# The seam between two halves of a masked stream: moments ahead of the next mask, and a last chunk in two pieces

## The edit

On DVE no chunk of the second half is masked in stage "start", which stands ahead of the moments, and four instead of three in stage "norm", which stands behind the normalised rows. On PE no chunk is multiplied in "start" and three instead of two in "gates", which stands behind the gates and the first key and query. The spare matmuls at the seam go from 5, 1, 3 to 1, 8, 3. Chunk 19 is masked in two instructions of one tile each, and PE waits for each piece by itself, as chunk 39 already was; the counts that PE waits for in the second half rise by one.

```diff
-PE_AHEAD = {"start": 1, "norm": 0, "gates": 2, "keys": 0, "values": 1, "first": 1, "pair0": 2, "pair1": 1, "pair2": 3,
+PE_AHEAD = {"start": 0, "norm": 0, "gates": 3, "keys": 0, "values": 1, "first": 1, "pair0": 2, "pair1": 1, "pair2": 3,
             "pair3": 8}
-DVE_AHEAD = {"start": 1, "norm": 3, "clip0": 0, "scan0": 1, "clip1": 0, "scan1": 0, "first": 1, "pair0": 2,
+DVE_AHEAD = {"start": 0, "norm": 4, "clip0": 0, "scan0": 1, "clip1": 0, "scan1": 0, "first": 1, "pair0": 2,
              "pair1": 1, "pair2": 3, "pair3": 4}

-WARM_SEAM = (5, 1, 3)
+WARM_SEAM = (1, 8, 3)

 # VectorE, mask_chunk(n)
-                    step = 1 if n == 2 * NCH - 1 else TC
+                    step = 1 if c == NCH - 1 else TC

 # TensorE, multiply_chunk(n)
-                pe.wait_ge(masked, n + 1)
+                pe.wait_ge(masked, n + 1 + half)
                 for i, (t, k) in enumerate(rows_of(c)):
-                    if i and n == 2 * NCH - 1:
-                        pe.wait_ge(masked, n + 2)
+                    if i and c == NCH - 1:
+                        pe.wait_ge(masked, n + 2 + half)
```

## What the kernel has to compute

```python
# x (64, 5000), weight (16, 5000, 128), mask (5000, 128)
W = weight * mask[None, :, :]
h = jnp.einsum('bg,egp->bep', x, W) + bias[None, :, :]
h = h + attention(layernorm(h))     # rms norm, gates, causal products
h = h + experts(layernorm(h))       # router, one expert for each row
```

## Where the time went without the edit

| what | before |
| --- | --- |
| time, median of 3 runs | 227.76 us (227.4 to 227.95) |
| profiled execution: its own time | 229.26 us |
| its span on the core | 227.2 us |
| mean granted clock of TensorE | 0.977 |
| busy: PE, DVE, ACT, POOL | 185.8, 173.3, 61.2, 42.3 us |
| chain that ended last, by engine | PE 43%, DVE 25%, DMA 16%, issue 6% |
| of it, masking on line 689 | 18% |

### Its profile

The page is one execution under the profiler, slowest core; times in us unless marked ns, Lnnn a source line. Parts: engine busy times, 40 slices in busy tenths (PEclk is TensorE's granted clock), DMA queues, the critical chain, the costliest instruction groups (busy, mean ns, idle before and its releaser), DMA issues.

```text
span 227.2 us, 3927 instructions
## 1 busy us (share of the span) xinstructions
PE 185.8 (82%) x1465; PEld 92.2 (41%) x1465; DVE 173.3 (76%) x281; ACT 61.2 (27%) x141; POOL 42.3 (19%) x69
## 2 busy tenths in 40 slices
PE   0079674679889999999989899999998696999980
PEld 0012111121212432345533136325787344999970
DVE  0447879999997999788999975697774774788730
ACT  1000000000001429721110002669521402766640
POOL 7970000000000110000000001010005250366651
PEclk9999799999999999999999999999999799999996
DMA  7899999999999999999989705960000012320000
GB/s 176 315 404 420 423 427 417 423 423 418 418 385 418 417 414 409 422 418 295 421 304 388 303 0 169 420 247 3 3 4 27 24 48 63 78 76 26 15 25 0
DMA packets 13006, 57.28 MB, mean 252 GB/s; under 512 B 2656, under 2 KB 5378, under 8 KB 7740
## 3 DMA queue, kind: packets, MB, share of 16 engines
q1 hardware_dynamic: 10964, 54.85, 61.6%
q0 software_dynamic: 1088, 2.12, 2.7%
q10 hardware_dynamic: 936, 0.08, 0.3%
HBM read 52.47 MB, written 5.02 MB: 253 GB/s over the span
## 4 chain that ended last, share of the span: by engine, by line
PE 43%; DVE 25%; DMA 16%; issue 6%; SPq 3%; ACT 2%; POOL 2%; DVEq 0%; POOLq 0%
DVE ring L689 18%; DMA ring<-in_w_main 9%; PE bank L1033 7%; PE bank L1277 6%; PE bank L1287 6%; DMA ring<-in_w_rest 5%; PE bank L1163 4%; PE bank L1084 3%; PE bank L1130 3%; PE bank L1170 2%; PE bank L1192 2%; PE bank L1210 2%; PE bank L1147 2%; PE bank L1140 2%; SPq L391 1%
## 5 line engine op out<-in xcount | busy, mean ns | idle before, releaser
L1033 PE MATMUL bank<-ring,xT 128*64 128x512 f32 (+1 forms) x320 | 82.4, 643 | 26.8 <-DVE ring L689 15.5
L689 DVE TENSOR_TENSOR ring<-ring,maskt 128x2048 f32<-128x2048 f32 (+1 forms) x39 | 85.3, 2230 | 9.7 <-DMA ring<-in_w_main 9.5
L1033 PEld LDWEIGHTS bank<-ring,xT 128*64 128x64 f32 (+1 forms) x320 | 21.3, 143 | 80.2 <-DVE ring L689 40.5
L560 ACT ACTIVATE hraw<-bank 128x512 f32<-128x512 f32 x2 | 1.2, 597 | 86.2 <-DVE stats L693 86.2
L516 POOL DMA_DIRECT2D h_rows<-hraw x4 | 2.4, 606 | 115.8 <-ACT hraw L560 115.8
L526 POOL DMA_INDIRECT out_tower<-kraw,ks x15 | 16.8, 1123 | 20.3 <-DVE kraw L1001 12.0
L652 ACT ACTIVATE cum<-bank,att 128x128 f32<-128x128 f32 x60 | 17.1, 368 | 8.4 <-PE bank L1277 8.3
L1277 PE MATMUL bank<-gl,att 128*128 128x128 f32 x120 | 16.2, 278 | 0.8 <-ACT gl L642 0.6
L1277 PEld LDWEIGHTS bank<-gl,att 128*128 128x128 f32 x120 | 14.6, 192 | 1.6 <-ACT gl L642 1.1
L509 POOL DMA_INDIRECT sorted_rows<-rows,slot_i x8 | 7.8, 970 | 28.9 <-DVE slot_i L775 27.1
L1041 PE MATMUL bank<-restart,ones_bf 128*128 128x512 bf16 x42 | 11.2, 417 | 0.0
(11 more groups left out here) (158 smaller groups left out, 220.7 us busy)
## 6 DMA issues: line engine op xcount, KB each, us to landing
ring<-in_w_main SPq DMA_DIRECT2D x38, 1024.0 KB, 13.0
sorted_rows<-zero_rows SPq DMA_DIRECT2D x4, 726.0 KB, 16.2
ring<-in_w1b SPq DMA_DIRECT2D x1, 2064.0 KB, 8.4
ring<-in_w SPq DMA_DIRECT2D x1, 2048.0 KB, 13.0
maskt<-in_m_main SPq DMA_DIRECT2D x3, 512.0 KB, 14.1
xT<-in_x_t SPq DMA_DIRECT2D x1, 1248.0 KB
ring<-in_w_main SPq DMA_DIRECT2D x2, 512.0 KB
ks<-sorted_rows SPq DMA_DIRECT2D x15, 66.0 KB, 1.8
```

Source lines behind the costliest of these rows:

```text
L689: nc.vector.tensor_tensor(v[:, r:r + step], v[:, r:r + step], m, ALU.mult).then_inc(masked, 1)
L1033: mm = nc.tensor.matmul(sums(half)[s * B:(s + 1) * B, :], xT[0:k, t, :], v[0:k, i, s * NU:(s + 1) * NU, :], start=(t == GT - 1), stop=(t = ...
```

## On the chip

New time over old: 1.0032, so close to no change.

The changed kernel takes 228.77 us (median of 22 runs, 227.98 to 229.94), the kernel before 227.90 us (22 runs, 227.35 to 229.44). The ratio is 1.0032, 95% interval 1.0018 to 1.0046: slower by 0.3%, or 0.4 to 1.05 us of 227.9.

What follows compares the result with a forecast made beforehand. The prediction took the chain through the seam and PE's chunks behind the first query as the bound: 1.6 us gained, about 1.8 lost, in sum 0.1 to 0.4 us more, so 228.0 us, 8 times in 10 within 226.8 to 228.7.

Steps and rivals of the forecast that it cites:

- within 0.3%: Whole kernel: the time stays within 0.3% of the kernel before; chance 0.57.
- slower by over 0.3%: Whole kernel: the time rises by more than 0.3%; chance 0.21.
- The moments will wait only for PE's end of chunk 19, and the split brings that end forward.: At the seam: PE starts chunk 19 near 68.0 instead of 68.57 us, ends near 69.95, and alone releases the moments.
- The moments start 1.6 us earlier.: At the seam: moments, normalised rows and gates come about 1.6 us earlier than the first trace's moments at 71.58 us.
- The third chunk costs 1.8 us on the chain.: Behind the first query: PE's chunk 20 adds about 1.8 us, as two chunks there take 3.59.
- VectorE's idle time ahead of the moments is covered by its later wait for PE's second query.: VectorE idles about 1.4 instead of 0.79 us; its clip's 0.7 us delay is mostly covered by a later 1.35 us wait.
- The way to the slower side that the prediction named: VectorE's 0.7 us comes out whole, the first scaled query ending later than PE's chunk; with more for the split, 228.6 us.
- Behind the second query the order is unchanged.: After PE's second query: the order of work stays as before, so no further gain or loss is added.

## Review

### Why the prediction was right about the path and short in the size

The prediction was 228.0 us, 0.1 to 0.4 us more than before and so no measurable change; the kernel became 0.3% slower, about 0.7 us (interval 0.4 to 1.05). The sign and the path were as forecast, the size was not. The likeliest outcome by the forecast, within 0.3%, was missed by a little; slower by over 0.3% had a chance of 0.21. The median of 228.77 us is just above the stated range of 226.8 to 228.7 us; counted from the 227.76 us that the forecast started from, the ratio gives 228.5 us, inside it. The range held because it was wide, not because the sum was close.

The main cause of the slowdown is chunk 20 on PE. Before, PE multiplied it while VectorE took the moments, off the chain; after, PE multiplies it behind the first query and ahead of the values, on the chain. From the moments to PE's second query the traces show 21.63 and 21.68 us before and 23.65 us after: about 2.0 us. Moved in the kernel before, together with the spare matmuls but with VectorE's order and chunk 19 as they were, this chunk gave the same 23.64 us and a time of 229.87 us against 227.91. The spare matmuls are not the cost: they stand ahead of the gates, and the gates' matmuls start 4.48 us behind the moments with either number of them. With one chunk less at that place in the changed kernel, PE staying one chunk further behind to the stream's end, the time was 227.89 us against 227.80 us of the kernel before (ratio 1.0000, 0.9978 to 1.0022).

Point by point:

- *The moments will wait only for PE's end of chunk 19, and the split brings that end forward.* Right. They started 1.49 us behind the end of chunk 19's mask; the forecast's own figures (68.51 and 69.95 us) gave 1.44. In the changed kernel PE runs chunks 18 and 19 without a gap.
- *The moments start 1.6 us earlier.* This step was wrong in its size. It measured the gain against the one trace at hand, in which VectorE had waited 0.79 us for the transfer of chunk 20. In a second trace of the same kernel there was no such wait, the moments came 2.21 instead of 3.07 us behind the mask, and the gain against it is 0.72 us. In the four traces of kernels that mask chunk 20 right behind chunk 19 (the kernel before twice, once with chunk 19 in two pieces, once with PE's chunk 20 moved) the wait was 0.79, 0, 0.53 and 0 us; with their mean of 0.33 us the gain is about 1.1 us, an estimate from four executions. In the second trace PE ended chunk 19 only 0.21 us before the moments started, so most of the 0.72 us must come from PE's earlier end and little from masking chunk 20 later. Why the transfer was late in two executions is not known.
- *The third chunk costs 1.8 us on the chain.* The right term, mis-sized a little: about 2.0 us (three chunks took 5.60 us on the chain where two had taken 3.59). The forecast took half of the two chunks' time, but the chunk that was added, the one with a full tile and a rest, is a slower one: with it two chunks took 3.95 us on PE (in the kernel with PE one chunk later), where two others, 18 and 19, took 3.65.
- *VectorE's idle time ahead of the moments is covered by its later wait for PE's second query.* Right. With 1.14 us of that idle time filled by half of chunk 20's mask, the kernel took 228.54 us, ratio 1.0044 (1.0015 to 1.0073) to before, no faster than the changed one within what the runs can tell: VectorE waited longer further on. The way to the slower side that the prediction named, this idle time coming out whole, did not happen; the loss came by another.
- *Behind the second query the order is unchanged.* Right: from there to the second half's moments both kernels take 44.87 us.

With the measured terms, 2.0 us lost and about 1.1 gained make 0.9 us, inside the measured interval; with the forecast's terms, 1.8 and 1.6, they made 0.2.

Two statements of the Trainium skill bear on this. In "TensorE: Matmul & The Clock Gate", Step-by-step: what each phase is for, it says that matmuls stay in program order, and only weight loads are pulled ahead; the trace agrees, as the first value matmul follows the third chunk (79.34 + 5.60 = 84.94 us) and doesn't pass it, though its normalised rows were ready at 73.9 us (start of the gates' matmuls). In "Perfetto Trace Analysis", Optimization Strategy, it says to take the engine that limits a regime, find the gaps on it and what blocks it. In this trace that step finds no gap, as PE, which limits the stretch from the gates to the second query, runs through it without one; the new gap stood on the other engine, and closing 1.14 us of it gave nothing that the runs can tell, while taking one chunk out of PE's run gave back the loss.

What stays open: whether the split alone gains anything. On the kernel before it took 227.54 us, ratio 0.9973 (0.9946 to 1.0000), and its trace names no path for a gain. Open too is how the gain at the seam divides between the split and the later mask of chunk 20.

### What to carry to other kernels

When a step is brought forward, look at what filled the time that it used to wait: work that was free in that shadow must go somewhere, and if its engine runs without a gap from there on, it comes out whole. Measure the expected gain on more than one execution when the row that carries it is a wait for a transfer; such a wait can be there in one execution and gone in the next. Idle time on the engine that the change visibly stalls is not the cost until a run that fills it is faster.

### What the runs showed that was not expected

The stage from PE's second query to the second half's moments, with 15 chunks still to be masked, repeats to 0.01 us: 44.86 or 44.87 us in all six traces, of five kernels, in which PE's order behind that query is unchanged. Differences of a few tenths at the seam can so be read from single traces by stages, while the spans of two traces of one kernel differ by more than the change is worth (227.2 and 225.9 us for the kernel before).

The other two traces are those with PE one chunk later. With that edit alone the stage took 44.86 us too, but not by the same path: VectorE waited 0.19 and 0.34 us for the last chunks' transfers, and its wait for PE ahead of the moments was 2.61 instead of 3.04 us. With VectorE's wait filled as well, the second query came 1.78 us earlier than in the changed kernel, but the stage behind it took 45.53 us: VectorE waited 0.18, 0.20, 0.17 and 0.33 us for those transfers, and 0.66 us of the gain were given back. A slot's next transfer goes out only when PE is through with the slot, so PE one chunk behind sends the last transfers later. The traces agree: the last of them goes out 30.3 us behind the second query with PE one chunk later and 28.9 us behind it in the changed kernel, and none of the six other traces has a wait for a transfer in this stage.
